# A transformer layer on eight cores: late weight loads put behind the first head tiles, rows of maxima issued earlier in the queue, and the key sums split between VectorE and GpSimd

## The chip, the cores and the metric

The kernel runs on one Trainium2 chip, on all 8 of its cores (cores 0 to 3 are one die, 4 to 7 the other). Each core computes the whole layer for its own two of the 16 batch elements, with all the weights; nothing is exchanged. The metric is device microseconds (us) of the slowest core from one launch.

## The reference

One conditioned transformer layer in float32, with batch 16, sequence 512, width D = 512, 16 heads of 32, hidden width 2048:

```
t_attn = cond @ wt_attn + bt_attn            # shift_a, scale_a per batch element
xn   = layernorm(x) * ln1_w + ln1_b;  xn = xn * (1 + scale_a) + shift_a
q, k, v = xn @ wq + bq, xn @ wk + bk, xn @ wv + bv
attn = softmax(q k^T / sqrt(32));  x = x + (attn v) @ wo + bo
t_ffn = cond @ wt_ffn + bt_ffn               # shift_f, scale_f
xn   = layernorm(x) * ln2_w + ln2_b, modulated the same way
x    = x + gelu(xn @ w1 + b1) @ w2 + b2
```

## The kernel before

The program is written out by hand for each engine: a list of instructions in a fixed order, joined by semaphores. No scheduler moves anything. The attention part is a grid of time slots: a pass has 64 slots (`tau` 0 to 63), and there are three passes, numbered -1, 0 and 1. Pass 0 attends for the first batch element, pass 1 for the second; pass -1 only makes the first scores. Tables give the slot in which each engine takes up a piece of work (`UNITS` for the projections to q, k, v and the output, `TURNS` for transposes, `STACK_AT` for copies of heads, `ADD_AT`, `RECIP_AT`, `NORM_AT`, `ATTN_AT`). A slot is only a place in the order of each engine's list; its length is whatever the engines need.

Precision: each float32 factor of a projection is split into a high part, rounded by ScalarE (`round_weight`, line 683), and a low rest, subtracted by VectorE or GpSimd (line 875 or 1126), and three products are summed.

One head pair (two heads) goes through these steps:

- **Stacks.** q and k of a head, in parts, are copied by 3 DMAs of 128 KB into `stack` (line 1225), a ring of eight heads. SyncE (SP) issues all DMAs of the kernel, from one queue.
- **Maxima.** In every second slot TensorE multiplies a pair of score tiles in the orientation query by key (`s_pair`, line 557); VectorE takes the negative maxima of the rows (line 960). There are 8 such steps for a head pair. The next scores wait for the last maxima (`max_done`); in pass -1 two buffers alternate, so there they wait for the maxima before the last.
- **Rows.** The 8 rows of maxima of a head pair are turned by TensorE (line 571), copied by ScalarE (line 770), and one DMA of 4 KB puts them into a row of `stack` (line 1214), so that the second product subtracts the maximum by itself. The DMA stands in SP's list two slots after the transpose.
- **Tiles.** TensorE multiplies the transposed scores (`st_pair`, line 543) with that row, ScalarE takes the exponential (line 793, `probs`, a ring of 6 pairs), and TensorE multiplies by v (line 486). The steps are numbered m = 0 to 63, one for every second slot. A first stream has the even head pairs, a second the odd ones, interleaved.
- **Key sums.** GpSimd adds two exponential tiles of 128x1024 (line 1118, `add_pair`) into `x_sums` (first stream) or `y_sums` (second), and TensorE sums those over the keys (line 501). VectorE takes reciprocals in four pieces (line 932, slots 9 to 12 of every 16) and multiplies them in (line 938); ScalarE and VectorE then make the high and low part of the attention output (lines 741 and 943).

In the opening, SP loads x, the condition weights `wt_attn` (halves 1 and 0, each as two DMAs of 512 KB), and the halves of the weights of k, q, v, o. TensorE multiplies the condition by its weights, the result is turned (line 434), VectorE makes scale and shift (`modulation`, lines 857 to 870), and ScalarE applies them to the transposed x (line 813). The same is done for `wt_ffn`: half 1 in pass -1, half 0 in pass 0. In slots 19 to 30 of pass 0 the second batch element is transposed and modulated (lines 775, 778, and 896 for the low part on VectorE).

The feed-forward part after slot 63 of pass 1 is a loop of 32 steps (lines 518 and 639) that the diff leaves alone.

## Time and profile before

| what | us |
|---|---|
| median of 2 runs (462.07 to 466.54) | 464.31 |
| the profiled execution | 464.4 |
| its span, slowest core (core 3) | 462.9 |
| spans of the other cores | 454.7 to 461.7 |
| TensorE busy on core 3 | 428.2 (93%) |
| VectorE busy | 269.6 (58%) |
| ScalarE busy | 186.9 (40%) |
| GpSimd busy | 132.3 (29%) |

The span runs from the first to the last instruction of a core; 1.5 us of the execution's time lie around it. TensorE's busy share holds modelled ends of pipelined matmuls, so it shows where the engine stands idle, not how near it is to its peak. The granted clock is 0.974 of full speed on core 3 and 0.985 on cores 0 to 2. In the 40 slices of the page nearly all of what lies under 9 tenths of TensorE's time is ahead of slice 25, that is in the opening and the attention part; the feed-forward part from about 290 us on is dense.

### The profile page before, as it was taken

The numbers are of one execution on the slowest core, as the hardware profiler recorded it, in microseconds if no ns is written. First come the engines' busy times: TensorE is split into PE (matmuls) and PEld (weight loads), VectorE is DVE, ScalarE is ACT, GpSimd is POOL, SyncE is SP. The second block draws the span as 40 slices with busy tenths as digits, with TensorE's granted clock in tenths as the row PEclk, the third lists the DMA queues.
The fourth block names the chain that finished last, engine by engine and source line by source line (L and its number), as shares of the span: only waits on it lengthen the run. The fifth ranks groups of instructions, "written<-read, shape, count | busy, mean of one in ns | idle before, by whom it ended". The sixth has DMA issues, their size and how long they took to land.

```text
span 462.9 us, 6980 instructions; the slowest of 8 cores (454.7 to 462.9 us)
## 1 busy us (share of the span) xinstructions
PE 428.2 (93%) x2104; PEld 299.9 (65%) x2104; DVE 269.6 (58%) x352; ACT 186.9 (40%) x266; POOL 132.3 (29%) x82
## 2 busy tenths in 40 slices
PE   5889797998699999999987899999999999999997
PEld 5666675553456464666733446888888888888885
DVE  4467543357556574858479679764534665454423
ACT  0364133466145454533356782412235533333310
POOL 4046145422344334443444344140040011110000
PEclk9999898998799999999998899999999999999999
DMA  7997515113204153222413032722112453331002
GB/s 184 299 326 182 133 64 114 32 39 71 68 0 100 38 153 76 70 69 69 115 47 92 23 92 69 252 67 81 56 45 93 137 185 112 101 105 47 1 0 92
DMA packets 23349, 45.14 MB, mean 98 GB/s; under 512 B 3472, under 2 KB 3600, under 8 KB 23312
## 3 DMA queue, kind: packets, MB, share of 16 engines
q1 hardware_dynamic: 23312, 44.68, 34.1%
q8 instruction: 19, 0.31, 0.3%
q14 instruction: 18, 0.15, 0.1%
HBM read 29.92 MB, written 2.10 MB: 69 GB/s over the span
## 4 chain that ended last, share of the span: by engine, by line
PE 75%; DVE 9%; issue 5%; DMA 4%; ACT 4%; SPq 2%; ACTq 0%; DVEq 0%
PE ps L518 17%; PE st_pair L639 9%; PE s_pair L639 9%; PE ps L450 8%; PE s_pair L557 7%; PE st_pair L543 5%; PE ps L486 5%; PE ps L403 5%; PE ps L460 5%; PE ps L501 3%; DMA wt_raw_attn<-wt_attn 3%; DVE recip L932 2%; ACT probs L793 1%; DVE neg_max L960 1%; DVE w_ring L885 1%
## 5 line engine op out<-in xcount | busy, mean ns | idle before, releaser
L960 DVE TENSOR_REDUCE neg_max<-s_pair 128x2 f32<-128x1024 f32 x60 | 73.3, 1221 | 77.1 <-PE s_pair L557 67.2
L793 ACT ACTIVATE probs<-st_pair 128x1024 f32<-128x1024 f32 x64 | 65.5, 1023 | 73.2 <-PE st_pair L543 72.7
L1118 POOL TENSOR_TENSOR x_sums<-probs 128x1024 f32<-128x1024 f32 x16 | 38.3, 2395 | 118.2 <-ACT probs L793 110.2
L543 PE MATMUL st_pair<-stack 97*128 97x512 f32 x128 | 43.3, 420 | 10.1 <-ACT probs L793 5.7
L557 PE MATMUL s_pair<-stack 96*128 96x512 f32 x120 | 43.9, 448 | 7.4 <-DVE neg_max L960 7.1
L1053 DVE CAST hid<-hid_full 128x512 fp32r<-128x512 f32 x32 | 16.1, 504 | 59.0 <-PE s_pair L639 56.5
L518 PE MATMUL ps<-xnT,w_ring 128*128 128x512 f32 x192 | 48.8, 402 | 1.7 <-ACT hid_full L837 0.9
L557 PEld LDWEIGHTS s_pair<-stack 96*128 96x128 f32 x120 | 19.7, 196 | 45.3 <-issue 43.8
L639 PE MATMUL st_pair<-w_ring,hid 128*128 128x512 f32 x192 | 48.9, 390 | 0.1
L837 ACT ACTIVATE hid_full<-ps,vec 128x512 f32<-128x512 f32 x32 | 22.0, 687 | 66.6 <-PE ps L518 66.0
L639 PE MATMUL s_pair<-w_ring,hid 128*128 128x512 f32 x192 | 48.7, 389 | 0.0
L518 PE MATMUL ps<-attnT,w_ring 128*128 128x512 f32 x192 | 46.1, 389 | 0.0
L518 PEld LDWEIGHTS ps<-xnT,w_ring 128*128 128x128 f32 x192 | 36.1, 192 | 13.9 <-issue 6.5
L1118 POOL TENSOR_TENSOR y_sums<-probs 128x1024 f32<-128x1024 f32 x16 | 38.7, 2420 | 19.5 <-ACT probs L793 12.7
L639 PEld LDWEIGHTS st_pair<-w_ring,hid 128*128 128x128 f32 x192 | 35.9, 188 | 8.7 <-issue 1.3
L639 PEld LDWEIGHTS s_pair<-w_ring,hid 128*128 128x128 f32 x192 | 36.0, 188 | 7.5
L518 PEld LDWEIGHTS ps<-attnT,w_ring 128*128 128x128 f32 x192 | 36.0, 188 | 7.5
L486 PE MATMUL ps<-probs,v_op 128*32 128x512 f32 x256 | 36.7, 618 | 0.0
L543 PEld LDWEIGHTS st_pair<-stack 97*128 97x128 f32 x128 | 22.1, 196 | 18.4 <-issue 15.1
L932 DVE RECIPROCAL recip<-ps 128x128 f32<-128x128 f32 x32 | 28.9, 930 | 0.4 <-PE ps L501 0.4
L1055 DVE TENSOR_TENSOR hid<-hid_full,hid 128x512 fp32r<-128x512 f32 x32 | 24.3, 761 | 3.3
L1110 POOL TENSOR_TENSOR x_sums<-x_sums,b_b 128x512 f32<-128x512 f32 x4 | 6.2, 1547 | 66.3 <-DVE hid L1055 66.3
(140 smaller groups left out, 591.3 us busy)
## 6 DMA issues: line engine op xcount, KB each, us to landing
stack<-staging SPq DMA_DIRECT2D x84, 128.0 KB, 2.4
raw<-w SPq DMA_DIRECT2D x32, 256.0 KB, 2.7
raw_high<-w SPq DMA_DIRECT2D x32, 256.0 KB, 2.8
wt_raw_attn<-wt_attn SPq DMA_DIRECT2D x4, 512.0 KB, 10.5
xz<-x_part SPq DMA_DIRECT2D x2, 1024.0 KB, 7.6
wt_raw_ffn<-wt_ffn SPq DMA_DIRECT2D x4, 512.0 KB, 9.0
stack<-staging_second SPq DMA_DIRECT2D x12, 128.0 KB, 2.4
xz<-x_part SPq DMA_DIRECT2D x2, 512.0 KB, 6.2
```

Of the source, the lines that this page charges most:

```text
L403: last = pe.matmul(bank[:], r(attnT[:, a, g, n * P:(n + 1) * P]), r(w_o[:, c, g, :]), start=(m == 0), stop=(m == 11))
L450: last = pe.matmul(bank[:], r(w_at[kind][:, a, part, n * P:(n + 1) * P]), r(lnT[bb][:, c, part, :]), start=(part == 0 and j == 0), stop=(p ...
L486: last = pe.matmul(U[HD * q:HD * (q + 1), :], v_op[:, kt, (2 * hp + e) % NH, :], probs[:, 2 * (m % PRING) + e, :], start=(kt == 0), stop=( ...
L518: last = pe.matmul(HB[i % 2][:], r(w1_ring[:, i % FRING, a, k, :]), r(fnT[b][:, d, k, :]), start=(k == 0 and j == 0), stop=(k == KD - 1 an ...
L543: pe.matmul(ST[e][:], r(stack[0:97, 1, h, kt * P:(kt + 1) * P]), r(stack[0:97, 0, h, :]), start=True, stop=True).then_inc(st_ready, 1)
L557: pe.matmul(s_banks(b + rel, pair)[0][e][:], r(stack[0:96, 0, h % RING, (s + e) * P:(s + e + 1) * P]), r(stack[0:96, 1, h % RING, :]), sta ...
L639: last = pe.matmul(ACC[q][:], r(hid[:, 2 * (i % 2) + a, q * P:(q + 1) * P]), r(w2_ring[:, i % FRING, d, :]), start=(c == 0 and j == 0), st ...
L793: act.activation(probs[:, mine, :], st_pair[:], ACT.Exp, scale=SCALE).then_inc(full_done, 1)
L932: dve.reciprocal(recip[:, c], SUM[:, c]).then_inc(recip_done, 1)
L960: dve.tensor_reduce(neg_max[:, h // 2 % 2, h % 2, s:s + 2], s_banks(bb, (SUB * h + s) // 2)[1][:], AX.X, ALU.max, negate=True).then_inc(ma ...
L1055: dve.tensor_tensor(r(hid[:, 2 * (i % 2) + LO, :]), hid_full[:, i % 2, :], hid[:, 2 * (i % 2) + HI, :], ALU.subtract).then_inc(hid_lo, 1)
L1118: pool.tensor_tensor(y_sums[:] if y else x_sums[:, part], probs[:, 2 * (first % PRING):2 * (first % PRING) + 2, :], probs[:, 2 * (second % ...
```

## The change

What it does, part by part:

1. **Opening.** `wt_attn` half 0 is loaded ahead of the first half of wk. ScalarE first runs one small copy (which loads its table) and then copies both condition results, and only then rounds wk. VectorE makes scale and shift before it splits wk. TensorE transposes the second half of x before it turns the condition.
2. **Late loads.** wo is loaded after the first 15 stack DMAs (slot 51 of pass -1) and no longer before them; `wt_ffn` half 1 goes from slot 42 to 59 of pass -1, half 0 from slot 63 to slot 4 of pass 0. The work that hangs on them moves too: wo is rounded in slots 59 and 61, the first condition product of `wt_ffn` (slot 53 of pass -1) goes to slot 3 of pass 0, its scale (slot 61) to slot 5. The two v units of pass -1 are spread evenly over slots 50 to 61.
3. **Rows.** The DMA of the rows of maxima stands one slot after the transpose in SP's list, not two.
4. **Transposes of the second x** are in slots 14, 19, 21 and 27 and not in 19, 21, 27 and 30; GpSimd's rows for them come in slots 3, 4, 6 and 7. The attention output of group 0 is in slot 30 (31 before), that of group 5 in slot 54 of pass 1 (46 before).
5. **Key sums.** VectorE adds the tiles of the first stream, in one instruction of 128x1024, one slot after the place at which GpSimd had it. GpSimd adds only the second stream, in two instructions of 128x512.

```diff
-        W_SPLIT_AT = {36: ("k", 1), 41: ("q", 1), 45: ("v", 0), 48: ("v", 1), 51: ("o", 0), 54: ("o", 1)}
+        W_SPLIT_AT = {36: ("k", 1), 41: ("q", 1), 45: ("v", 0), 48: ("v", 1), 59: ("o", 0), 61: ("o", 1)}
...
-                 (-1, "q", 0, 1, [46] * SUB, 47), (-1, "v", 0, 0, [50, 50, 51, 53], 55), (-1, "v", 0, 1, [57, 57, 58, 59], 60),
+                 (-1, "q", 0, 1, [46] * SUB, 47), (-1, "v", 0, 0, [50, 52, 54, 56], 57), (-1, "v", 0, 1, [58, 59, 60, 61], 62),
...
-                       + [(19, "x", 1, 0), (21, "x", 1, 1), (27, "x", 1, 2), (30, "x", 1, 3)]
+                       + [(14, "x", 1, 0), (19, "x", 1, 1), (21, "x", 1, 2), (27, "x", 1, 3)]
...
-        ATTN_AT = {31: 0, 46: 1, 62: 2, 78: 3, 103: 4, 110: 5, 126: 6}
+        ATTN_AT = {30: 0, 46: 1, 62: 2, 78: 3, 103: 4, 118: 5, 126: 6}
...
-        WT_LOAD_AT = {(-1, 42): 1, (-1, 63): 0}
-        CONDITION_AT = {(-1, 53): 1, (0, 10): 0}
+        WT_LOAD_AT = {(-1, 59): 1, (0, 4): 0}
+        CONDITION_AT = {(0, 3): 1, (0, 10): 0}
...
-        MOMENTS_AT, ROWS_AT = 5, {6: 0, 7: 1, 13: 2, 14: 3}
+        MOMENTS_AT, ROWS_AT = 0, {3: 0, 4: 1, 6: 2, 7: 3}
...
@@ VectorE
+                def add_pair(hp, part):
+
+                    first, second = pair_step(hp, 2 * part), pair_step(hp, 2 * part + 1)
+                    wait(dve, full_done, second + 1)
+                    wait(dve, sums_done, hp - 1 + part)
+                    dve.tensor_tensor(x_sums[:, part],
+                                      probs[:, 2 * (first % PRING):2 * (first % PRING) + 2, :],
+                                      probs[:, 2 * (second % PRING):2 * (second % PRING) + 2, :],
+                                      ALU.add).then_inc(x_added, 2)
...
+                        if b >= 0 and tau and 64 * b + tau - 1 in ADD_AT and ADD_AT[64 * b + tau - 1][0] % 2 == 0:
+                            add_pair(*ADD_AT[64 * b + tau - 1])
                         if 64 * b + tau in RECIP_AT:
                             reciprocals(*RECIP_AT[64 * b + tau])
...
-                split_first_weight("k", 1)
                 dve.wait_ge(vec_landed, DMA)
                 modulation(0, "scale")
                 modulation(0, "shift")
+                split_first_weight("k", 1)
...
@@ GpSimd
-                    pool.tensor_tensor(y_sums[:] if y else x_sums[:, part],
-                                       probs[:, 2 * (first % PRING):2 * (first % PRING) + 2, :],
-                                       probs[:, 2 * (second % PRING):2 * (second % PRING) + 2, :],
-                                       ALU.add).then_inc(pair_added, 1)
+                    for e in range(2):
+                        pool.tensor_tensor(y_sums[:, e, :] if y else x_sums[:, part, e, :],
+                                           probs[:, 2 * (first % PRING) + e, :], probs[:, 2 * (second % PRING) + e, :],
+                                           ALU.add).then_inc(y_added if y else x_added, 1)
...
-                        if 64 * b + tau in ADD_AT:
+                        if 64 * b + tau in ADD_AT and ADD_AT[64 * b + tau][0] % 2:
...
@@ SyncE
-                            if kind == "neg" and when + 2 == tau and rel in live:
+                            if kind == "neg" and when + 1 == tau and rel in live:
...
+                        if (b, tau) == (-1, 51):
+                            load_weight("o", 0)
+                            load_weight("o", 1)
...
                 sp.dma_start(vec[:], vecs).then_inc(vec_landed, DMA)
+                load_condition(0, wt_attn, 0)
                 load_weight("k", 0)
-                load_condition(0, wt_attn, 0)
```

The places on which the prediction rests, as the two programs have them.

SP's list in pass -1, before (`wt_raw_ffn_83` is half 1, `wt_raw_ffn_82` half 0 of the second condition weights):

```order
L1202 DMA xz<-x_part 128x4x512
L1178 DMA w_raw_o<-wo 128x1024 x2
L1175 DMA wt_raw_ffn_83<-wt_ffn 128x1024 x2
L1225 DMA stack<-staging 32x2x512 x12
L1225 DMA stack<-staging_second 32x2x512 x3
L1214 DMA stack<-rows 1x8x128
L1225 DMA stack<-staging_second 32x2x512 x9
L1175 DMA wt_raw_ffn_82<-wt_ffn 128x1024 x2
L1214 DMA stack<-rows 1x8x128
```

The same stretch now:

```order
L1218 DMA xz<-x_part 128x4x512
L1238 DMA stack<-staging 32x2x512 x12
L1238 DMA stack<-staging_second 32x2x512 x3
L1194 DMA w_raw_o<-wo 128x1024 x2
L1227 DMA stack<-rows 1x8x128
L1238 DMA stack<-staging_second 32x2x512 x3
L1191 DMA wt_raw_ffn_83<-wt_ffn 128x1024 x2
L1238 DMA stack<-staging_second 32x2x512 x6
L1227 DMA stack<-rows 1x8x128
L1191 DMA wt_raw_ffn_82<-wt_ffn 128x1024 x2
L1227 DMA stack<-rows 1x8x128
```

wo and half 1 moved from ahead of the stacks to among them; wo now stands directly ahead of the first rows of maxima.

VectorE's list for one group of 16 slots in pass 0 (slots 41 to 48), before; `s_pair` rows are the maxima:

```order
L932 RECIPROCAL recip<-ps 128x128 [waits sums_done,normed]
L960 TENSOR_REDUCE neg_max<-s_pair 128x2 [waits s_ready]
L932 RECIPROCAL recip<-ps 128x128 x2
L922 SCALAR_TENSOR_TENSOR staging<-ps,vec,staging 128x512 [waits qk_hi]
L960 TENSOR_REDUCE neg_max<-s_pair 128x2 [waits s_ready]
L932 RECIPROCAL recip<-ps 128x128
L938 TENSOR_TENSOR heads_raw<-heads_raw,recip 128x512 [waits u_copied,recip_done]
L960 TENSOR_REDUCE neg_max<-s_pair 128x2 [waits s_ready]
L943 SCALAR_TENSOR_TENSOR attnT<-heads_raw,vec,attnT 128x512 [waits attn_hi]
L960 TENSOR_REDUCE neg_max<-s_pair 128x2 [waits s_ready,neg_turned]
```

The same now:

```order
L946 RECIPROCAL recip<-ps 128x128 [waits sums_done,normed]
L974 TENSOR_REDUCE neg_max<-s_pair 128x2 [waits s_ready]
L936 TENSOR_TENSOR x_sums<-probs 128x1024 [waits full_done,sums_done]
L946 RECIPROCAL recip<-ps 128x128 x2
L926 SCALAR_TENSOR_TENSOR staging<-ps,vec,staging 128x512 [waits qk_hi]
L974 TENSOR_REDUCE neg_max<-s_pair 128x2 [waits s_ready]
L946 RECIPROCAL recip<-ps 128x128
L952 TENSOR_TENSOR heads_raw<-heads_raw,recip 128x512 [waits u_copied,recip_done]
L974 TENSOR_REDUCE neg_max<-s_pair 128x2 [waits s_ready]
L957 SCALAR_TENSOR_TENSOR attnT<-heads_raw,vec,attnT 128x512 [waits attn_hi]
L974 TENSOR_REDUCE neg_max<-s_pair 128x2 [waits s_ready,neg_turned]
```

The add stands in slot 10 of the 16, between the maxima and two reciprocals; with them a low part of q (line 922, now 926) and the next maxima stand behind it. Line 922 frees the DMAs of the next heads.

VectorE's list at slots 28 to 34 of pass 0, before:

```order
L960 TENSOR_REDUCE neg_max<-s_pair 128x2 [waits s_ready]
L932 RECIPROCAL recip<-ps 128x128
L896 TENSOR_TENSOR xnT<-xt,xnT 128x512 [waits xn_hi]
L938 TENSOR_TENSOR heads_raw<-heads_raw,recip 128x512 [waits u_copied,recip_done]
L960 TENSOR_REDUCE neg_max<-s_pair 128x2 [waits s_ready]
L960 TENSOR_REDUCE neg_max<-s_pair 128x2 [waits s_ready,neg_turned]
L896 TENSOR_TENSOR xnT<-xt,xnT 128x512 [waits xn_hi]
L943 SCALAR_TENSOR_TENSOR attnT<-heads_raw,vec,attnT 128x512 [waits attn_hi]
L960 TENSOR_REDUCE neg_max<-s_pair 128x2 [waits s_ready] x3
```

The same now:

```order
L974 TENSOR_REDUCE neg_max<-s_pair 128x2 [waits s_ready]
L946 RECIPROCAL recip<-ps 128x128
L900 TENSOR_TENSOR xnT<-xt,xnT 128x512 [waits xn_hi]
L952 TENSOR_TENSOR heads_raw<-heads_raw,recip 128x512 [waits u_copied,recip_done]
L974 TENSOR_REDUCE neg_max<-s_pair 128x2 [waits s_ready]
L957 SCALAR_TENSOR_TENSOR attnT<-heads_raw,vec,attnT 128x512 [waits attn_hi]
L974 TENSOR_REDUCE neg_max<-s_pair 128x2 [waits s_ready,neg_turned]
L974 TENSOR_REDUCE neg_max<-s_pair 128x2 [waits s_ready]
L936 TENSOR_TENSOR x_sums<-probs 128x1024 [waits full_done,sums_done]
```

The low part of the last x tile has left the place behind slot 32's maxima (it was slot 32, it is slot 29), and the low part of the attention output stands one pair of maxima earlier.

## Rows read from the trace of the kernel before

**Rows 1.** The cores view: span and mean granted TensorE clock of a core.

```profile
core 1: 459.2 us, clock 0.985
core 3: 462.9 us, clock 0.974
```

**Rows 2.** The page, part 4: the chain that ended last, by engine.

```profile
PE 75%; DVE 9%; issue 5%; DMA 4%; ACT 4%; SPq 2%; ACTq 0%; DVEq 0%
```

**Rows 3.** Windows: length, busy PE, PEld, DVE, ACT, POOL (instructions), clock, DMA share, GB/s.

```profile
152.00:176.00 24.00, 23.25 (x130) 13.40 (x128) 15.43 (x16) 12.22 (x16) 9.63 (x5) 1.00 0.39 107
```

**Rows 4.** Timeline, opening: start, length, engine, line, operation; idle before and its releaser.

```profile
16.67 1.05 PE L425 MATMUL ps<-wt_raw_attn,cond_quad 128*32 128x512 f32 x4 [0.78 <-DMA wt_raw_attn<-wt_attn]
17.82 1.23 DVE L875 TENSOR_TENSOR w_k<-w_raw_k,w_k 128x1024 fp32r<-128x1024 f32 x1 [2.86 <-ACT w_k L683]
18.56 1.05 PE L425 MATMUL ps<-wt_raw_attn,cond_quad 128*32 128x512 f32 x4 [0.84 <-DMA wt_raw_attn<-wt_attn]
22.69 0.78 ACT L813 ACTIVATE xt<-st_pair,mod 128x512 f32<-128x512 f32 x1 [2.39 <-DVE mod L870]
29.89 2.97 PE L450 MATMUL ps<-attnT,w_q 128*128 128x512 f32 x12 [0.20 <-DVE w_q L875]
```

**Rows 5.** Timeline, from the first tile (m = 0) to m = 3.

```profile
52.16 0.70 PE L543 MATMUL st_pair<-stack 97*128 97x512 f32 x2 [1.12 <-DVE neg_max L960]
54.32 1.15 PE L557 MATMUL s_pair<-stack 96*128 96x512 f32 x2 [1.46 <-DVE neg_max L960]
55.27 3.40 PE L450 MATMUL ps<-attnT,w_k 128*128 128x512 f32 x9
64.58 0.63 PE L543 MATMUL st_pair<-stack 97*128 97x512 f32 x2
```

**Rows 6.** Timeline, SP's DMAs and the tile m = 6; fourth row: landing times of `wt_raw_ffn` after 45 us.

```profile
34.57 7.88 SPq L1225 DMA_DIRECT2D stack<-staging  x12
53.62 1.01 SPq L1175 DMA_DIRECT2D wt_raw_ffn<-wt_ffn  x2
...
DMA to landing us min/median/max: 5.6/6.0/6.3
...
72.17 0.35 SPq L1235 DMA_DIRECT2D bo_b<-bo  x1
72.64 0.71 SPq L1214 DMA_DIRECT2D stack<-rows  x1
76.73 0.70 PE L543 MATMUL st_pair<-stack 97*128 97x512 f32 x2 [2.47 <-DMA stack<-rows]
```

**Rows 7.** Timeline, slots 32 to 37 of pass 0.

```profile
114.45 2.37 POOL L1118 TENSOR_TENSOR x_sums<-probs 128x1024 f32<-128x1024 f32 x1 [8.93 <-ACT probs L793]
115.11 2.27 DVE L896 TENSOR_TENSOR xnT<-xt,xnT 128x512 fp32r<-128x512 f32 x1
117.30 2.83 DVE L943 SCALAR_TENSOR_TENSOR attnT<-heads_raw,vec,attnT 128x512 fp32r<-128x512 f32 x1
121.51 1.19 PE L557 MATMUL s_pair<-stack 96*128 96x512 f32 x2 [4.23 <-DVE neg_max L960]
122.50 3.87 PE L450 MATMUL ps<-xnT,w_k 128*128 128x512 f32 x9
```

**Rows 8.** Timeline, slots 58 to 62 of pass 0 (slots 10 to 14 of a group).

```profile
160.53 2.39 POOL L1118 TENSOR_TENSOR y_sums<-probs 128x1024 f32<-128x1024 f32 x1 [2.22 <-ACT probs L793]
160.86 1.23 DVE L960 TENSOR_REDUCE neg_max<-s_pair 128x2 f32<-128x1024 f32 x1 [2.27 <-PE s_pair L557]
162.00 1.76 DVE L932 RECIPROCAL recip<-ps 128x128 f32<-128x128 f32 x2
164.24 1.22 DVE L960 TENSOR_REDUCE neg_max<-s_pair 128x2 f32<-128x1024 f32 x1
165.89 0.73 PE L557 MATMUL s_pair<-stack 96*128 96x512 f32 x2
```

**Rows 9.** Timeline, VectorE in slot 46 of pass 1.

```profile
247.33 3.05 DVE L1004 TENSOR_SCALAR staging<-xz,neg_mean,rstd 128x512 f32<-128x512 f32 x2
```

More of the change, by code:

```diff
@@ L313, in s_banks, with added @@
             return (ST, st_pair) if first and pair % 2 == 0 else (S, s_pair)
-        def add_count(hp, part):
-            return ADDS.index((hp, part)) + 1
+        def added(eng, hp, part):
+            wait(eng, y_added if hp % 2 else x_added, 2 * (2 * (hp // 2) + part + 1))
         def unit_bank(i):
@@ L492, in add_keys @@
                     for hp in (2 * g, 2 * g + 1):
-                        wait(pe, pair_added, add_count(hp, part))
+                        added(pe, hp, part)
                     if part == 0:
@@ L579, in one_pass @@
                                     wait(pe, *turn_bank_freed(64 * b + when))
+                                    wait(pe, mod_summed, 4)
                                 else:
@@ L620, in _ @@
                     last.then_inc(x_turned, 1)
+                turn_condition(0, 1)
+                stay_warm(KEEP_WARM[1], ps[7])
+                for k in range(KD):
+                    condition(0, 0, k)
                 stay_warm(KEEP_WARM[2], ps[7])
@@ L788, in one_pass @@
                             wait(act, st_ready, 2 * m + 2)
+                            if m == 2:
+                                act.wait_ge(w_lo_done, len(W_PIECES) - W_FIRST)
                             if m >= PRING:
@@ L834, in _ @@
                         wait(act, av_done, 58 // 2 + 1)
-                        wait(act, pair_added, add_count(*(PAIRS[58][0], PAIRS[58][1] // 2)))
-                        wait(act, pair_added, add_count(*(PAIRS[59][0], PAIRS[59][1] // 2)))
+                        for hp, kt in PAIRS[58:60]:
+                            added(act, hp, kt // 2)
                     act.activation(hid_full[:, i % 2, :], HB[i % 2][:], ACT.Gelu,
```

34 lines of the change are left out of this document (14 added, 20 removed), and 2 rows, old and new, of the table STACK_AT.

## The prediction

> **What bounds the kernel now.** I read the cores first, then the chain of waits, then the windows by stage, then the timeline at each place that the diff touches. The profiled execution took 464.4 us, 1.5 more than the span of its slowest core, and stands 0.1 above the median of 464.31. The slowest core is core 3 [rows 1]; the cores differ by up to 8 us, and core 1, with more of its clock, is 3.7 us shorter. All terms below are for core 3 and are summed against 464.4.
>
> The chain lies on TensorE for three quarters, on VectorE for 9% and on DMAs for 4% [rows 2]. In the middle of the attention part TensorE is busy 23.25 of 24 us, at full clock, while VectorE has 15.43 and GpSimd 9.63 [rows 3]. So a wait that is taken from TensorE is worth its length, and work that is given to VectorE costs nothing until the scores wait for its maxima. Three places hold waits of TensorE that the diff touches: the opening, with the start of pass 0, the tile m = 6, and slot 36.
>
> **The opening, from the start to tile m = 3: -5.** Two things come sooner ahead of the stacks. The two pieces of wt_attn half 0 are used 1.9 us apart (16.67 and 18.56) [rows 4]; that is the time of one load of 512 KB, and wk, one such load, now stands behind them, so the last piece lands about 1.9 earlier. Between its product and scale and shift TensorE also does transposes of x, which now come before: from 18.56 to ScalarE's first use at 22.69 are 4.1 us [rows 4], of which I take 0.9 away. With a little for VectorE's split of wk, which falls to the wrong side, 2.6 us are left. wk must then land by 18.6, be rounded and split; both fit beside the wait for scale and shift.
>
> Then the stacks. SP needs 7.88 us for 12 DMAs [rows 6], so 15 take 9.9, and from 34.57 - 2.6 it comes to wo at 41.8. wo is 1 MB, like wt_ffn half 0, which landed 5.6 to 6.3 us after each issue in a quiet queue [rows 6]: wo is there at about 48, and the first rows of maxima, issued right behind it, hardly sooner. That a small DMA lands with the large one ahead of it shows at 72.64: the rows were there only at 76.6, 4 us later, behind the bias of 72.17 [rows 6]. So tile m = 0 starts at about 48 and not at 52.16 [rows 5], 4.2 sooner. The maxima are done by then, since VectorE no longer makes scale between them and v is spread over the slots.
>
> From m = 0 to m = 3 now pass 12.4 us [rows 5]. In them are a wait of 1.46 for the last maxima and nine matmuls in 3.40, 0.38 each, against 0.25 each at 29.89 [rows 4, 5]: the lower clock level (1.2 GHz of 2.4), after TensorE had stood idle. Both go; I take 3.5 with what else runs slow there. Added are the product with wt_ffn, 1.05 and about as much idle behind it [rows 4], and its transposes, together about 2.5. That leaves -1.0, and with the 4.2 the term is -5.2. Ends: if m = 0 has to wait for nothing but the maxima, -7; if the product with wt_ffn waits for its load (asked for at about 47, after wo, the rows and one more head, so there at 53, when TensorE, six us after m = 0, is only just due), or ScalarE's rounding of wo holds the first exponentials, -2.
>
> **Rows sooner: -2.4.** Tile m = 6 waited 2.47 us for the rows, issued at 72.64 behind three stack DMAs and the bias [rows 6]. Now they go first, as soon as ScalarE has copied them, about 1.2 us sooner and with no bias ahead. Ends: -1.2 for the issue alone, -4 if the lower clock that follows in core 3 goes with it. The other rows were in time and gain nothing. What is queued behind SP's earlier wait, the stacks of the next heads, has two to seven slots to spare.
>
> **Slot 36: -6.3.** The low part of x takes 2.27 us where 128x512 takes 0.7 elsewhere (half of the 1.23 of 128x1024 [rows 4], plus a start), while GpSimd adds at 114.45; the next, at 117.30, takes 2.83 [rows 7]. Each ends when GpSimd's add does. With them the maxima are late, TensorE stands 4.23 us, and then runs nine matmuls in 3.87, at the lower level [rows 7], some 2 more than at full. In the new order neither of the two stands beside an add: they are in slots 29 and 31, the adds of GpSimd behind slots 26 and 34. Both losses go: -6.3. Ends: -2, if the clock would have held anyway (core 1), and -6.7.
>
> **VectorE's adds: +9.** An add of 128x1024 costs VectorE 1.23 [rows 4], against 2.37 on GpSimd [rows 7]. Of 16, nine stand where VectorE has idle time behind (the maxima of slot 10 began after 2.27 of idle [rows 8], and slots 2 and 4 are like it) or no maxima follow; they cost nothing while that idle lasts, and 1.2 each if it did not. Six stand in slot 10 of a group (slots 26, 42, 58, 74, 90, 106) with maxima to come, and one, in slot 58 of pass 1, without. There the maxima end at 162.1 while GpSimd has been adding since 160.53 [rows 8]. In halves its second instruction runs from 161.7 to 162.95. By what rows 7 show, the add waits for that, 0.9, and takes 1.2: everything behind moves by 2.1 to 2.3. The maxima of slot 12 then end not at 165.46 but at 167.7, and the scores of slot 14, which ran at 165.89 [rows 8], wait 1.8. The groups do not all carry the same work for TensorE, so I take a little less, 1.5, for each of six. (The heads for slot 16, whose DMAs hang on the low part of q behind the add, get later by as much and so can't give the time back.) Ends: 0.3 each, if the add gets in without waiting for GpSimd (0.8 by the sum above) and half of that is eaten by slack, and 2.3 each, if all the delay reaches TensorE.
>
> The Trainium skill (SBUF — State Buffer, Who interferes with whom) speaks against this part. It says that VectorE with two inputs in SBUF and GpSimd reading SBUF take one shared port by an exclusive lock, for a whole instruction, whoever issued first, and that a tensor_reduce never takes it. The maxima and reciprocals between, unlike lines 896 and 943, have kept their lengths beside GpSimd [rows 8], so the trace agrees. By it the 0.9 us of waiting stand in all six groups, 5 of the 9 us; were there no lock the sum would be 5 lower.
>
> **The end of attention: 0.** Two normalised rows take 3.05 for what is 1.0 alone [rows 9], because GpSimd adds beside them; halves shorten such stays by up to 1.2 each. Against that go the add in slot 42 (in the six), the one in slot 50, and ScalarE's attention output of group 5, now amid its exponentials, 0.7. I set 0, with 2 to either side. The feed-forward loop is untouched.
>
> **Sum.** -5.2 - 2.4 - 6.3 + 9.0 = -4.9: 464.4 - 4.9 = **459.5 us**, 1.0% less than the median.
>
> **Rivals.**
> (A) *The adds are hidden.* VectorE is idle 8.6 of 24 us [rows 3], so the delay may be eaten before TensorE asks. The six cost 2 and not 9: 452.5, faster by 2.5%. For it is the idle time; against it that the reciprocals stand close behind the add, where that idle is not. 0.25.
> (B) *The late loads are the new wait.* TensorE waits for wt_ffn half 1 in slot 3, or ScalarE for wo before the first exponential, and the opening gives 1 and not 5: 463.7. For it are 6 us to landing with 2 MB asked for within 6 us; against it the few bytes otherwise in the queue. 0.17.
> (C) *VectorE becomes the bound* and the time is worse than before. All twelve adds of slots 2 and 10 with maxima behind them cost TensorE their 1.23 and a stay of 1.0: 27 us and not 9, with the three gains kept: 464.4 - 13.9 + 27 = 477.5. It decides from where VectorE's queue no longer empties between slot 14 of one group and slot 10 of the next; at 15.4 of 24 us plus 4.5 it should. 0.06. With half of that, 468 to 474, another 0.05.
> (D) *The stall of slot 36 only moves:* the low parts meet VectorE's own add or a late half of GpSimd and the clock falls again. 459.5 + 6 = 465.5. 0.09.
>
> **Numbers.** My forecast has 0.38, from 455 to 463. Range 450 to 468: from A with a good opening to D with some of C; under a fifth is left out. Faster by over 2% (under 455.0; 2% is about what a measurement of this kernel tells from none) is most of A and the lower edge of the forecast: 0.29. Slower by over 2% (over 473.6) is C: 0.08. The rest, 0.63, lies within.
>
> **What would show it.** Tile m = 0 at 47 to 49 us, m = 3 at 59 to 60; no DMA wait at m = 6. No idle time of TensorE over 2 us around slot 36, and the clock of that stretch at 1.00. In every group from pass 0's slot 26 on: VectorE's add 1.2 long by itself but over 2 in the profile, since its stay counts in, and scores of slot 14 released by VectorE after 1 to 2 us. A group of 16 slots in 25.9 us and not 24.4 would prove the fourth term; 24.4 would prove A. The prediction is wrong if the first exponential waits for wo beyond 50 us, or if the adds take 1.23 throughout.

## The result, and the profile after

The changed kernel takes 466.34 us (median of 43 runs), the kernel before 464.43 (42 runs). The ratio is 1.0046, with a 95% interval of 1.0031 to 1.006: it is slower by 2 us, where 459.5 was forecast. (Profiles and ratios here are of executions in which no die was disturbed.)

The page of the changed kernel and its cores; compare [rows 1] and [rows 2]:

```profile
span 464.8 us, 7007 instructions; the slowest of 8 cores (457.7 to 464.8 us)
PE 427.9 (92%) x2106; PEld 300.0 (65%) x2106; DVE 287.3 (62%) x368; ACT 186.7 (40%) x267; POOL 99.3 (21%) x82
PE 72%; DVE 11%; issue 5%; DMA 5%; ACT 4%; SPq 0%; ACTq 0%; DVEq 0%; POOL 0%; POOLq 0%
```

TensorE's busy time is the same. GpSimd has lost 33 us and VectorE has gained 18; in the chain of waits VectorE has grown from 9 to 11% and TensorE has shrunk from 75 to 72%.

What an average hides, the starts of single tiles show. I read the start of the matmuls that take the key-query tile m (line 543 before, 544 after) from the timeline of each of the eight cores and take the mean:

| mean over 8 cores, us | m=0 | m=5 | m=8 | m=18 | m=19 | m=40 | m=63 |
|---|---|---|---|---|---|---|---|
| before | 52.3 | 71.1 | 82.6 | 114.4 | 122.3 | 188.7 | 264.5 |
| changed | 50.4 | 70.1 | 80.5 | 113.5 | 117.8 | 189.6 | 266.0 |
| step, before | | 18.8 | 11.5 | 31.8 | 7.9 | 66.4 | 75.8 |
| step, changed | | 19.7 | 10.4 | 33.0 | 4.4 | 71.8 | 76.4 |

By tile 19 the changed kernel leads by 4.5 us; at tile 40 the lead is gone. Core 3, on which the prediction was worked out, leads by 5.8 us at tile 19, but has lost 1.8 at tile 3, where a gain of 5.2 was due. So two things need an account: an opening that gives nothing in the slowest core, and a loss behind tile 8 that takes back what the step from 18 to 19 gains. From the start of tile 63 to the end every core of both kernels takes 194.8 to 195.0 us, so all that differs lies ahead of it.

**The opening.** SP's queue in core 3 of the changed kernel (start, length of issue; compare [rows 6]):

```profile
41.69 1.84 SPq L1238 DMA_DIRECT2D stack<-staging_second  x3
43.57 1.07 SPq L1194 DMA_DIRECT2D w_raw_o<-wo  x2
44.81 0.78 SPq L1227 DMA_DIRECT2D stack<-rows  x1
45.70 1.90 SPq L1238 DMA_DIRECT2D stack<-staging_second  x3
47.70 1.02 SPq L1191 DMA_DIRECT2D wt_raw_ffn<-wt_ffn  x2
```

ScalarE, same core:

```profile
50.50 1.06 ACT L683 ACTIVATE w_o<-w_raw_o 128x1024 fp32r<-128x1024 f32 x1 [5.14 <-DMA w_raw_o<-wo]
52.41 1.06 ACT L683 ACTIVATE w_o<-w_raw_o 128x1024 fp32r<-128x1024 f32 x1 [0.86 <-DMA w_raw_o<-wo]
61.88 0.69 ACT L718 ACTIVATE staging<-ps,vec 128x512 fp32r<-128x512 f32 x1 [1.28 <-DMA stack<-staging_second]
```

TensorE, same core:

```profile
52.84 1.19 PE L544 MATMUL st_pair<-stack 97*128 97x512 f32 x2 [4.17 <-DMA stack<-rows]
54.68 4.04 PE L451 MATMUL ps<-attnT,w_k 128*128 128x512 f32 x9
```

The row of maxima, 4 KB, is issued at 44.81 and used at 52.84, 8.0 us later, behind the megabyte of wo. TensorE stands 4.17 us for it, and its next nine matmuls take 4.04 us, at the low level of its clock (0.50 granted from 52.8 to 58.7). ScalarE rounds wo until 53.5, so it would have held the first exponential (54.13) at about the same place.

The first stacks are issued at 33.73 and not at 34.57: 0.84 us sooner, not 2.6. The loads of wt_attn in core 3, first before, then changed (x4: issue lengths, first and last issue; the longest landing is that of the last piece), and TensorE at the product with half 0, changed:

```profile
L1175 SPq DMA_DIRECT2D wt_raw_attn<-wt_attn x4: 464/570/711, 2.5 to 5.9; - x4
DMA to landing us min/median/max: 7.4/10.5/12.5
```

```profile
L1191 SPq DMA_DIRECT2D wt_raw_attn<-wt_attn x4: 429/568/782, 2.5 to 5.1; - x4
DMA to landing us min/median/max: 7.4/9.9/11.7
```

```profile
16.75 0.63 PE L435 MATMUL ps<-ident,t_rows_attn 128*128 128x128 f32 x4
17.21 1.06 PE L526 MATMUL ps<-ident 128*128 128x128 f32 x8
18.20 1.07 PE L426 MATMUL ps<-wt_raw_attn,cond_quad 128*32 128x512 f32 x8
```

The last piece lands at 16.8 and not at 18.4. But the product with it starts at 18.20, without a wait for a load: the turn of the other half and the matmuls of line 526, which only keep TensorE busy, stand ahead of it in the list.

**Slot 36.** VectorE in core 3, changed; compare [rows 7]:

```profile
112.80 0.75 DVE L957 SCALAR_TENSOR_TENSOR attnT<-heads_raw,vec,attnT 128x512 fp32r<-128x512 f32 x1 [0.17 <-ACT attnT L741]
116.28 1.23 DVE L974 TENSOR_REDUCE neg_max<-s_pair 128x2 f32<-128x1024 f32 x1 [1.30 <-PE s_pair L558]
117.42 2.06 DVE L936 TENSOR_TENSOR x_sums<-probs 128x1024 f32<-128x1024 f32 x1
```

Behind slot 32's maxima the low part of the attention output takes 0.75 us, not 2.83, and TensorE's longest stand there is 1.12 us, not 4.23: tiles 18 to 19 take 4.4 us in all eight cores. Before they took 5.2 to 5.3 in three cores and 9.0 to 9.7 in five.

**Slots 58 to 62.** VectorE, then GpSimd, then TensorE in core 3, changed; compare [rows 8]:

```profile
156.08 1.23 DVE L974 TENSOR_REDUCE neg_max<-s_pair 128x2 f32<-128x1024 f32 x1 [2.26 <-PE s_pair L558]
157.22 2.14 DVE L936 TENSOR_TENSOR x_sums<-probs 128x1024 f32<-128x1024 f32 x1
159.29 1.76 DVE L946 RECIPROCAL recip<-ps 128x128 f32<-128x128 f32 x2
160.97 0.65 DVE L926 SCALAR_TENSOR_TENSOR staging<-ps,vec,staging 128x512 fp32r<-128x512 f32 x1
161.54 1.21 DVE L974 TENSOR_REDUCE neg_max<-s_pair 128x2 f32<-128x1024 f32 x1
```

```profile
155.75 2.53 POOL L1135 TENSOR_TENSOR y_sums<-probs 128x512 f32<-128x512 f32 x2 [9.89 <-ACT probs L794]
```

```profile
162.89 0.70 PE L558 MATMUL s_pair<-stack 96*128 96x512 f32 x2 [1.70 <-DVE neg_max L974]
```

Read them in time. GpSimd adds from 155.75 to 158.28; the addition on VectorE is put down from 157.22, takes 2.14 us in place of the 1.21 that it takes alone (E10 below), and behind it stand two reciprocals and an evacuation before the next maxima. All ran back to back, and the scores of slot 14 wait 1.70 us. The prediction said 1.8. All sixteen additions of VectorE in that core (min/median/max ns):

```profile
L936 DVE TENSOR_TENSOR x_sums<-probs x16: 1211/2134/2307, 65.4 to 264.9; 128x1024 f32<-128x1024 f32 x16
```

Twelve of them take 2.06 to 2.31 us, and each of these starts 0.05 to 0.30 us after the second half of a GpSimd addition has started. The other four take 1.21 to 1.22: three have no GpSimd addition beside them, and one starts 0.24 us before GpSimd's.

### The profile page after: what moved, and what is told of

It is laid out like the page before. It is cut to its first block, busy times and chain, and to the rows that moved or that the text cites. A ratio compares the mean times of both kernels' runs of the same rounds, so it can differ in the third digit from the quotient of the medians.

```text
span 464.8 us, 7007 instructions; the slowest of 8 cores (457.7 to 464.8 us)
## 1 busy us (share of the span) xinstructions
PE 427.9 (92%) x2106; PEld 300.0 (65%) x2106; DVE 287.3 (62%) x368; ACT 186.7 (40%) x267; POOL 99.3 (21%) x82
## 4 chain that ended last, share of the span: by engine, by line
PE 72%; DVE 11%; issue 5%; DMA 5%; ACT 4%; SPq 0%; ACTq 0%; DVEq 0%; POOL 0%; POOLq 0%
PE ps L519 17%; PE st_pair L639 9%; PE s_pair L639 8%; PE ps L451 7%; PE s_pair L558 7%; PE st_pair L544 5%; PE ps L487 5%; PE ps L404 4%; PE ps L461 3%; DVE recip L946 3%; DMA stack<-rows 3%; DVE neg_max L974 3%; PE ps L502 2%; ACT probs L794 2%; DMA xz<-x_part 1%
## 5 line engine op out<-in xcount | busy, mean ns | idle before, releaser
L974 DVE TENSOR_REDUCE neg_max<-s_pair 128x2 f32<-128x1024 f32 x60 | 73.2, 1219 | 56.6 <-PE s_pair L558 49.4
L1135 POOL TENSOR_TENSOR y_sums<-probs 128x512 f32<-128x512 f32 x32 | 41.9, 1330 | 152.7 <-ACT probs L794 146.3
L544 PE MATMUL st_pair<-stack 97*128 97x512 f32 x128 | 44.5, 430 | 11.7 <-ACT probs L794 5.9
L558 PE MATMUL s_pair<-stack 96*128 96x512 f32 x120 | 42.4, 435 | 9.8 <-DVE neg_max L974 9.5
L639 PE MATMUL s_pair<-w_ring,hid 128*128 128x512 f32 x192 | 48.7, 389 | 0.0
L544 PEld LDWEIGHTS st_pair<-stack 97*128 97x128 f32 x128 | 22.3, 199 | 21.2 <-issue 18.4
L936 DVE TENSOR_TENSOR x_sums<-probs 128x1024 f32<-128x1024 f32 x16 | 30.6, 1910 | 0.0
L692 ACT ACTIVATE w_ring<-raw_high 128x512 fp32r<-128x512 f32 x30 | 18.4, 626 | 13.9 <-PE s_pair L639 13.9
```

The source lines that it names most:

```text
L544: pe.matmul(ST[e][:], r(stack[0:97, 1, h, kt * P:(kt + 1) * P]), r(stack[0:97, 0, h, :]), start=True, stop=True).then_inc(st_ready, 1)
L558: pe.matmul(s_banks(b + rel, pair)[0][e][:], r(stack[0:96, 0, h % RING, (s + e) * P:(s + e + 1) * P]), r(stack[0:96, 1, h % RING, :]), sta ...
L639: last = pe.matmul(ACC[q][:], r(hid[:, 2 * (i % 2) + a, q * P:(q + 1) * P]), r(w2_ring[:, i % FRING, d, :]), start=(c == 0 and j == 0), st ...
L936: dve.tensor_tensor(x_sums[:, part], probs[:, 2 * (first % PRING):2 * (first % PRING) + 2, :], probs[:, 2 * (second % PRING):2 * (second % ...
L974: dve.tensor_reduce(neg_max[:, h // 2 % 2, h % 2, s:s + 2], s_banks(bb, (SUB * h + s) // 2)[1][:], AX.X, ALU.max, negate=True).then_inc(ma ...
L1135: pool.tensor_tensor(y_sums[:, e, :] if y else x_sums[:, part, e, :], probs[:, 2 * (first % PRING) + e, :], probs[:, 2 * (second % PRING) ...
```

## The experiments

Each was run against the kernel before on the same chip; ratios are of medians. The kernel before itself took 463.5 to 467.0 us (medians) in the four groups of runs, which were on three chips, so ratios are compared, not times.

### Each part of the change alone

E1, the key sums alone: `add_pair` of the first stream on VectorE, of the second in halves.

```diff
+                        if b >= 0 and tau and 64 * b + tau - 1 in ADD_AT and ADD_AT[64 * b + tau - 1][0] % 2 == 0:
+                            add_pair(*ADD_AT[64 * b + tau - 1])
```

> Kernel before with the key sums split alone: the tiles of the first stream added by VectorE, those of the second by GpSimd in halves; opening, rows and transposes as before. Theory A (the additions on VectorE are the loss): in the traces of before and after the lead of core 3 falls by 1.0 at tile 24, 1.8 at 32, 1.2 at 35, 1.0 at 40, 0.5 at 41, 0.7 at 48 and about 1 at 56, some 7 to 8 us in all, 1.2 a group of eight tiles. This run then comes out 7 us above before, 471.5 (ratio 1.015), with waits of TensorE for neg_max of some 1.7 us once in each group and the addition at 1.9 us mean. Theory B (the rivals: the additions hide beside TensorE, and what after lost past tile 19 came from another part, the later transposes or the clock): 463 to 466, ratio within 0.3% of 1.

Measured: 1.0106 (1.0055 to 1.0156). Less than theory A's 1.015, well over B. From tile 19 to 40 it takes 71.7 us, and the changed kernel 71.8. What A had not seen: tile 18 to 19 takes 4.3 to 4.6 us in all cores here as well. The additions remove the stall of slot 36 by themselves, and that hides some of what they cost.

E2, the normalised rows, transposes and attention outputs at their new slots, alone:

```diff
-                       + [(19, "x", 1, 0), (21, "x", 1, 1), (27, "x", 1, 2), (30, "x", 1, 3)]
+                       + [(14, "x", 1, 0), (19, "x", 1, 1), (21, "x", 1, 2), (27, "x", 1, 3)]
-        MOMENTS_AT, ROWS_AT = 5, {6: 0, 7: 1, 13: 2, 14: 3}
+        MOMENTS_AT, ROWS_AT = 0, {3: 0, 4: 1, 6: 2, 7: 3}
```

> Kernel before with only the normalised rows, the x transposes and the attention outputs at their new slots; opening, rows of maxima and additions as before. Theory A: the stall of 4.6 us between tiles 18 and 19 goes in every core that has it (in the trace of before, core 3 lost 5, core 5 5, core 7 5.4, core 0 only 1), and nothing takes it back: 460 (ratio 0.990; ends 0.987 and 0.994). Theory B (the stall only moves to a later stack, weight or transpose): 464, ratio 0.997 to 1.003, and the tile after which the lead is lost can be named in the trace.

Measured: 0.9914 (0.9887 to 0.9942). Theory A. Tile 18 to 19 takes 4.3 to 4.4 us in six cores, 5.9 in two, and no later step is longer.

E3, the opening alone (order of the first loads, wo at slot 51, wt_ffn at slots 59 and 4):

```diff
-        WT_LOAD_AT = {(-1, 42): 1, (-1, 63): 0}
+        WT_LOAD_AT = {(-1, 59): 1, (0, 4): 0}
+                        if (b, tau) == (-1, 51):
+                            load_weight("o", 0)
+                            load_weight("o", 1)
```

> Kernel before with only the new opening: wt_attn half 0 ahead of wk, transposes of x ahead of the second product, wo and both halves of wt_ffn loaded behind the stacks. Theory A (the late loads delay the row of maxima in the same queue and the first exponentials): tile 0 at 47 to 53 us by core rather than 52, tile 5 at -4 to +2 us against before, the slowest core gains nothing: 463.5 to 465, ratio 0.998 to 1.002. Theory B (the opening brings its gain and the additions ate it): tile 5 4 to 5 us sooner in all cores, 459.5, ratio 0.990.

Measured: 1.0041 (1.0008 to 1.0075), slower, and above theory A's 0.998 to 1.002. The mean over the cores is 458.3 us, against 459.1 for before: most cores gain. But the slowest core of each, which is what is timed, takes 463.3 on average against 462.3, and the fastest 452.3 against 455.4. The opening makes the cores unequal, and the slowest decides.

E4, the rows of maxima one slot sooner, alone (`when + 2 == tau` becomes `when + 1 == tau`):

> Kernel before with only the rows of maxima issued one slot sooner. Theory A: tile 5 to tile 6 takes 3.3 us rather than 5.8 in core 3, 1 to 1.6 less in cores 0, 5 and 7, so 1.5 us less in all: 463, ratio 0.997 (0.994 to 0.999). Theory B: the row was hidden in most cores, and the time is the same to 0.1%.

Measured: 0.9971 (0.9939 to 1.0004), with tile 5 to 8 in 9.9 us rather than 11.5. Theory A by its size; the interval touches 1.

### The additions taken out, moved, and divided

E5, the changed kernel with the additions back on GpSimd, whole:

> The changed kernel with the additions put back on GpSimd, whole; everything else as changed. Theory A (the additions on VectorE cost about 1 us a group of eight tiles, less what they save at slot 36, where the stall is gone in the adds-only run too): parts measured so far are -0.9% for the transposes, -0.3% for the rows, +0.4% for the opening; 460.5, ratio 0.992 (0.988 to 0.996), with tile 19 to the last tile in 142 us rather than 149.5. Theory B (the changed kernel loses past tile 19 for another reason): 464 to 466, ratio 1.000 or above.

Measured: 0.9835 (0.9794 to 0.9876), below A's range. Tiles 19 to 40 take 66.1 us, not 71.8; 8 to 18 take 30.9, not 33.0; 40 to 63 take 74.4, not 76.4. The changed kernel is 1.0046, so the additions cost it 2.1%, 9.8 us, give or take 2 by the two intervals; the steps of the tiles give 2.1 - 0.3 + 5.7 + 2.0 = 9.5.

E9, all additions on GpSimd, each in halves:

> The changed kernel with all additions on GpSimd, but each in two halves as the change has them for the second stream. Theory A (the loss is VectorE's own time on the x additions, 1.9 us each behind which neg_max and reciprocals queue): the time of the run without VectorE additions, ratio 0.984 (0.980 to 0.989). Theory B (the halves cost: two instructions of 1.3 us where one took 2.4, and each holds VectorE off): 0.992 or more, with VectorE instructions of over 2 us beside them.

Measured: 0.9853 (0.9814 to 0.9892), as whole ones (0.9835). Theory A: the halves cost nothing that shows, the loss comes with the additions on VectorE.

E10, VectorE's additions four slots later:

```diff
-                        if b >= 0 and tau and 64 * b + tau - 1 in ADD_AT and ADD_AT[64 * b + tau - 1][0] % 2 == 0:
-                            add_pair(*ADD_AT[64 * b + tau - 1])
+                        if b >= 0 and 64 * b + tau - 5 in ADD_AT and ADD_AT[64 * b + tau - 5][0] % 2 == 0:
+                            add_pair(*ADD_AT[64 * b + tau - 5])
```

> The changed kernel with each VectorE addition issued four slots later (slots 6 and 14 of a group of 16, rather than 2 and 10, where three reciprocals and an evacuation stand behind it). Theory A (its place ahead of the reciprocals is the price: TensorE waits 1.7 us for the neg_max of slot 12): half of the 8 to 10 us comes back, ratio 0.994 (0.989 to 0.999), TensorE's waits for neg_max past tile 19 below 3 us. Theory B (VectorE's sum of work per group bounds, wherever the addition stands, or the exponentials now wait for it): 1.002 to 1.010.

Measured: 1.0108 (1.006 to 1.0156): theory A fell, and not because its wait stayed; it was the exponentials, as theory B's second half has it. Core 3 of this run, the line of the addition (min/median/max ns), then who waited past 120 us (us in total, times, longest):

```profile
L936 DVE TENSOR_TENSOR x_sums<-probs x16: 1209/1216/1218, 71.4 to 270.4; 128x1024 f32<-128x1024 f32 x16
```

```profile
ACT probs L794 <- DVE x_sums L936: 17.5, 10, 4.6
```

```profile
PE st_pair L544 <- ACT probs L794: 7.3, 7, 1.9
PE ps L451 <- ACT rows L769: 6.2, 3, 2.2
PE ps L570 <- DVE neg_max L974: 1.6, 1, 1.6
PE s_pair L558 <- DVE neg_max L974: 0.5, 1, 0.5
```

The waits of the scores for maxima are down to 0.5 us, as A wanted, and each addition takes 1.2 us: in this core none has a GpSimd addition beside it. But the ring of probabilities holds six tiles. The exponential six tiles on must wait for the addition that frees its place, and it does so ten times, for 17.5 us. TensorE then waits for ScalarE. A new wait took the place of the old one.

E11 and E13 divide the additions by part: on VectorE only the first of a group (slot 2), or only the second (slot 10); the other goes to GpSimd in halves.

```diff
-                        if b >= 0 and tau and 64 * b + tau - 1 in ADD_AT and ADD_AT[64 * b + tau - 1][0] % 2 == 0:
+                        if b >= 0 and tau and ADD_AT.get(64 * b + tau - 1, (1, 0)) in [(hp, 0) for hp in range(0, NH, 2)]:
```

(E13 has `(1, 1)` and `(hp, 1)`.)

> The changed kernel with only the first of the two x additions of a group on VectorE (slot 2), the second (slot 10, ahead of the reciprocals) on GpSimd in halves. Theory A (slot 10 is the place that costs, slot 2 lies in VectorE's idle time): ratio 0.986 (0.982 to 0.991), within 0.3% of the run without VectorE additions. Theory B (both places cost alike): half way, 0.994 to 0.996.

> The changed kernel with only the second x addition of a group on VectorE (slot 10, ahead of the reciprocals), the first (slot 2) on GpSimd in halves: the mirror of the run that came out at 0.979. Theory A (slot 10 alone makes the loss): TensorE waits 1.7 us once a group for neg_max, tile 19 to tile 40 in 71 us or more rather than 66, ratio 1.000 to 1.006. Theory B (the loss needs both additions, VectorE's sum of work): 0.985 to 0.992.

Measured: the first part on VectorE 0.9792 (0.9743 to 0.9842), below theory A's range and far from B's 0.994; the second part 0.9983 (0.9952 to 1.0014), just under theory A's range and far from B's. Tiles 19 to 40 take 66.3 and 71.7 us. TensorE's waits past 120 us in core 3 are, for E11 and then for E13:

```profile
PE s_pair L558 <- DVE neg_max L975: 1.9, 1, 1.9
```

```profile
PE s_pair L558 <- DVE neg_max L975: 7.5, 6, 1.7
```

The changed kernel has the same 7.5, in 6 waits:

```profile
PE s_pair L558 <- DVE neg_max L974: 7.5, 6, 1.7
```

The additions of slot 10 alone make the whole of these waits. Those of slot 2 take as long in the trace, a mean of 1917 ns in E11:

```profile
L937 DVE TENSOR_TENSOR x_sums<-probs 128x1024 f32<-128x1024 f32 x8 | 15.3, 1917 | 0.1
```

What the additions of slot 2 cost can be read from two pairs. Without those of slot 10 they cost nothing: from tile 8 to 63 E11 takes 1.4 us less than E5, and its ratio is no higher. With them the steps from tile 8 to 63 are 0.7 us longer (the changed kernel against E13), while the ratios differ by 0.6%, 2.9 us; why these two disagree stays open. The same slots 58 to 62 in E11's VectorE:

```profile
154.12 1.22 DVE L975 TENSOR_REDUCE neg_max<-s_pair 128x2 f32<-128x1024 f32 x1 [2.27 <-PE s_pair L558]
155.26 1.76 DVE L947 RECIPROCAL recip<-ps 128x128 f32<-128x128 f32 x2
156.94 0.65 DVE L926 SCALAR_TENSOR_TENSOR staging<-ps,vec,staging 128x512 fp32r<-128x512 f32 x1
157.50 1.22 DVE L975 TENSOR_REDUCE neg_max<-s_pair 128x2 f32<-128x1024 f32 x1
```

From one maxima to the next 3.4 us, where the changed kernel has 5.5.

E16 puts E11's first part alone on the kernel before, without the later transposes:

> Kernel before with only the key sums changed, and of these only the first x addition of a group on VectorE. Theory A (the stall of slot 36 was VectorE held off by a GpSimd addition, which is gone or shorter here): tile 18 to 19 in 4.4 us in all cores, and nothing lost after, 459.5, ratio 0.990 (0.986 to 0.994), as the earlier transposes alone. Theory B (the stall stands without the earlier transposes, since the y addition in halves still lies beside the evacuation): 0.997 to 1.001.

Measured: 0.9896 (0.9851 to 0.994); tile 18 to 19 takes 4.3 to 4.4 us in all eight cores. Theory A. VectorE there, in place of [rows 7]'s 2.27 and 2.83:

```profile
115.50 0.68 DVE L896 TENSOR_TENSOR xnT<-xt,xnT 128x512 fp32r<-128x512 f32 x1
116.09 0.74 DVE L954 SCALAR_TENSOR_TENSOR attnT<-heads_raw,vec,attnT 128x512 fp32r<-128x512 f32 x1
```

The slot of each is unchanged; GpSimd's addition beside them is gone (its next one starts at 117.56, behind both). That is the cause of the stall, shown apart from the transposes.

### The opening

Four runs ask what the new opening is worth once rows and transposes are in place: with the additions on GpSimd. E8 has rows and transposes only, E7 also the first loads and transposes of x in their new order; E5 above has the whole opening, and E6 has wo back at slot 36. E12 is E6 with wt_ffn half 1 at slot 63.

> The kernel before with the rows sooner and the earlier transposes alone. Theory A (the parts add): -0.9% and -0.3%, 458.3, ratio 0.989 (0.985 to 0.992). Theory B (they overlap, a row that comes sooner only waits in front of the same stall): 460, as the transposes alone, 0.992.

> The kernel before with the rows sooner, the earlier transposes, and of the opening only its first part (wt_attn half 0 ahead of wk, transposes of x ahead of the second product); loads of wo and wt_ffn as before. Theory A: the opening's first part is worth the 0.9 us that the stacks came sooner in the changed kernel, so 0.9 less than the run beside it: 457.5, ratio 0.987 (0.983 to 0.991). Theory B (that part costs: the weights wk and wq land later and the q and k products wait): 460 to 462.

> As the run without the VectorE additions, and the load of wo back at slot 36, ahead of the stacks, with wt_ffn left behind them. Theory A (wo, issued between the stacks and the row of maxima, is what delays that row and the rounding before the first exponential): the row lands 2.5 us after its issue, tile 0 at 47 to 48 us and tile 3 some 2 to 4 us sooner than in the run beside it: 458, ratio 0.987 (0.983 to 0.991). Theory B (wt_ffn half 1, or the stacks' own bytes, are the delay): tile 0 still at 50 to 52 in most cores, the same time as the run beside it to 0.2%.

> The run with wo at slot 36 and the additions on GpSimd, and half 1 of wt_ffn issued at slot 63, behind the last stack, rather than at 59. Theory A (that load, 1 MB ahead of six stack transfers, holds the evacuation that waits for the staging tile and so tile 1 to tile 3, 7.1 to 12 us there against 6.1 in the kernel before): tile 3 one to two us sooner in the mean of cores, 456, ratio 0.978 (0.974 to 0.982). Theory B (TensorE waits for wt_ffn in slot 3 instead, 1.2 us there already): same as 0.980 or 0.2% above.

| | ratio | m=0, earliest to latest core | m=5, mean | cores' mean span | slowest, mean |
|---|---|---|---|---|---|
| E8 | 0.9841 (0.9809 to 0.9873) | 52.0 to 54.5 | 71.9 | 453.5 | 456.2 |
| E7 | 0.9843 (0.9808 to 0.9879) | 51.2 to 55.5 | 71.3 | 452.5 | 456.2 |
| E5 | 0.9835 (0.9794 to 0.9876) | 46.9 to 51.8 | 68.7 | 450.9 | 455.8 |
| E6 | 0.980 (0.9757 to 0.9843) | 46.2 to 48.8 | 68.0 | 449.8 | 454.5 |
| E12 | 0.981 (0.9762 to 0.9858) | 47.0 to 48.7 | 69.4 | 450.8 | 454.2 |

(Spans are means over the executions of each; tiles are of the profiled one.) E8, rows and transposes together, gains 1.6%, where the two alone gained 0.3 and 0.9. The first part of the opening is worth nothing measurable: theory B's 460 to 462 for E7 did not come either. The whole opening brings tile 5 forward by 3.2 us in the mean and the slowest core by 0.4. E6 makes tile 0 equal in all cores, within 46.2 and 48.8, which is theory A's picture; its gain in time, 0.35%, lies inside the intervals. Then it loses some again before tile 3, at the load of wt_ffn. ScalarE past 38 us in core 3 of E6:

```profile
ACT staging L718 <- DMA stack<-staging_second: 4.4, 1, 4.4
```

In E12 this wait is gone from core 3, but tile 0 to tile 3 takes 14.7 us in the mean, not 13.6: theory B. TensorE now waits for wt_ffn itself, in core 3 for 0.9 us in two waits.

E15, the opening alone, but with wo at slot 36, to set beside E3:

> Kernel before with only the new opening, but wo loaded at slot 36 as it was. Theory A (the load of wo between the stacks and the row of maxima is what made the opening alone 0.4% slower): tile 0 at 46 to 49 us in all cores rather than 47.7 to 51.8, ratio 0.996 (0.992 to 1.000). Theory B (wt_ffn half 1 in slots 3 to 5 takes it all back whatever wo does): 1.002 to 1.006, as the opening alone.

Measured: 0.9972 (0.9945 to 1.000) against E3's 1.0041 (1.0008 to 1.0075). Tile 0 starts at 47.5 to 49.4 in all cores, and in core 3 without a wait for the row of maxima; the nine matmuls there take 2.20 us and not 4.04. Theory A: the late load of wo turns a gain of 0.3%, whose interval touches 1, into a loss of 0.4%.

E14 joins E11 and E12: the first part alone on VectorE, wo at slot 36, wt_ffn half 1 at 63.

> The two mended steps together: only the first x addition of a group on VectorE, wo loaded at slot 36, half 1 of wt_ffn at slot 63; rest as changed. Theory A (they add: 0.979 for the one, and 0.3% of wo and wt_ffn): 0.976 (0.972 to 0.980), 453.5 us. Theory B (the slowest core is set by where the low clock falls, and what each gives is lost there): 0.979 to 0.982.

Measured: 0.9784 (0.9736 to 0.9832), against 0.9792 for E11. The number lies in theory A's range, just under B's, and its interval covers both; the trace is on B's side. With tile 0 four us sooner than E11 in the mean (48.3, not 52.5), it ends where E11 ends; tile 3 is 1.7 sooner, tile 63 only 0.3. E11 and E14 have the lowest medians of this study, 2.1% under the kernel before; the intervals of E6 and E12 overlap theirs.

## Why the prediction missed, step by step

**The opening, -5.2: this is the step that failed.** By itself it measured +0.4%, +1.9 us. Three terms in it were wrong.
- The stacks came 0.84 us sooner in core 3, not 2.6. The load did nearly what I had said: its last piece landed 1.6 us sooner, where I took 1.9. But the product with it started at 18.20, where the second piece's had started at 18.56 [rows 4]. I had let the product follow the landing at once, and left out what stands ahead of it in TensorE's list: the turn of half 1 and the matmuls that keep the engine busy. From there to ScalarE's first use it takes 3.55 us (18.20 to 21.75) and not 4.13, 0.6 less where I took 0.9.
- wo and the row of maxima were to land at 48. ScalarE got wo at 50.5 and 52.4, and the row was used at 52.84. I took the landing from [rows 6], 5.6 to 6.3 us for a load in a quiet queue; here three stack transfers were just ahead, three more and another megabyte came close behind, and the row took 8.0. This is rival B, in the half that names ScalarE and wo: it waited 5.14 and 0.86 us for wo, and the first exponential came at 54.13, past the 50 us that the prediction named as a sign of being wrong. What B did not have is that TensorE waited at the same time for the 4 KB behind wo. Which of the two would have been enough was not separated; E15 takes both away, and with wo out of its way the opening gains 0.3%.
- From tile 0 to tile 3 the term had 3.5 us for a wait and a low clock that were to go, less 2.5 for the new product. Instead a wait of 4.17 came ahead of tile 0, and the nine matmuls behind it took 4.04 us where they had taken 3.40. Core 3 took 13.6 us to tile 3 and not 12.4, the mean of the cores 12.8 against 12.5.

And the unit was wrong: I summed for one core, while the time is that of the slowest. In the changed kernel tile 0 starts between 47.0 and 52.8 us, by core, where it had started between 51.4 and 52.8: the latest core has gained nothing.

**Rows sooner, -2.4:** alone -0.3%, -1.3 us. The DMA wait at m = 6 is gone, as said. Half the size, and core 3 of that trace had the longest wait: tile 5 to 6 took 5.8 us there and 4.2 in cores 0 and 2; with the rows sooner it takes 3.3 in all. The mean step from tile 5 to 8 fell by 1.6.

**Slot 36, -6.3:** right in mechanism, the GpSimd addition that holds VectorE's low parts (E16 shows it without moving them). Core 3 gained 5.2, and the time 0.86%, 4.0 us (E2). The size was that of core 3, and three of eight cores had only a short stall to lose. Core 0, before, beside [rows 7] (VectorE, then GpSimd):

```profile
111.86 0.68 DVE L896 TENSOR_TENSOR xnT<-xt,xnT 128x512 fp32r<-128x512 f32 x1
112.46 2.88 DVE L943 SCALAR_TENSOR_TENSOR attnT<-heads_raw,vec,attnT 128x512 fp32r<-128x512 f32 x1
```

```profile
111.85 2.94 POOL L1118 TENSOR_TENSOR x_sums<-probs 128x1024 f32<-128x1024 f32 x1 [8.01 <-ACT probs L793]
```

Here the two start within 0.01 us of each other, the low part of x takes its 0.68 us, GpSimd's addition 2.94 in place of 2.37, and only the second low part is held. TensorE stands 2.04 us. So it is in cores 0 to 2. In cores 3 to 7 GpSimd is 0.02 to 0.87 us ahead, both low parts are held, TensorE stands 4.23 to 4.26, and the granted clock falls behind it (0.62 from 118 to 127 us in core 3).

**VectorE's additions, +9:** right in sum and place, uneven in size. E5 gives 9.8 (8 to 12), the tile steps 9.5. The place is slot 10, with the reciprocals behind, the scores of slot 14 waiting 1.70 of 1.8 us foreseen, and slot 2 free or nearly (E11, E13). Around the six places, at tiles 12 to 16, 20 to 24, 28 to 32, 36 to 40, 44 to 48 and 52 to 56, the changed kernel takes 0.9, 1.1, 2.4, 1.0, 0.7 and 0.9 us more than E5 in the mean of the cores: 7.0, where I had six times 1.5. The other 2 to 3 us lie between them. The 2.4 holds a part that my term did not have: in cores 2 and 4 that step loses 3.2 and 3.3, and their granted clock from 158 to 168 us is 0.83, where core 3, at 1.00, loses 1.8. The Trainium skill's rule (SBUF — State Buffer, Who interferes with whom), that VectorE with two inputs in SBUF and GpSimd reading SBUF exclude each other for an instruction, has its number here: 1.21 us for the same addition when no GpSimd addition is near (E10), 2.06 to 2.31 when GpSimd's starts just before it, 1.21 when it starts just after, and maxima with a mean of 1.22. What the waiting alone cost was not measured apart.

**End of attention, 0:** from tile 40 to 63 the changed kernel takes 0.6 us more than before, and E5, without the additions, 1.4 less. That is within the 2 us to either side.

With the measured parts in the sum, +0 to +1.9 for the opening, -1.3, -4.0 and +9.8, it comes to +4.5 to +6.4; measured is +1.9. The parts are not independent: the additions and the transposes remove the same stall (E1, E2), and rows, transposes and opening together give 1.65% where alone they come to 0.74%. The groups of runs were on different chips and the intervals are up to 1.0% wide, so how much of that last difference is real stays open.

Of the rivals, A (additions hidden) is excluded by E5, C (VectorE the bound at every slot) by E11, D (the stall moves) by E2; B is what happened to the opening, and at a higher price than it named. E5 also shows that without the additions on VectorE the rest of this change is 1.6% faster than before.

## What to carry to other kernels

Before moving work to an engine that looks idle on average, ask at that slot what stands behind it in its queue: the same addition cost little or nothing in front of an idle stretch, and up to 1.7 us of TensorE in front of three short instructions and the next maxima. Moving it later is no cure by itself where the work frees a ring's place. A large load issued between small transfers that something waits for can delay them (here a row of 4 KB was used 8.0 us after its issue); put it ahead, before the small ones are due. A load that lands sooner brings nothing until the list of the engine that uses it lets that engine come to it. And where the slowest of eight cores is timed, weigh a step by its worst core: an opening that brings most cores forward may bring nothing.
